# The update gate of a GRU recurrence as one product of 512 columns in place of two halves of 256

### What is the reference?

```python
def cell(h, x):                       # h, x: [64, 512]; W: [512, 1536]
    gi = x @ W_ih + b_ih
    gh = h @ W_hh + b_hh
    i_r, i_z, i_n = jnp.split(gi, 3, axis=-1)
    h_r, h_z, h_n = jnp.split(gh, 3, axis=-1)
    r = jax.nn.sigmoid(i_r + h_r)
    z = jax.nn.sigmoid(i_z + h_z)
    n = jnp.tanh(i_n + r * h_n)
    h_new = (1.0 - z) * n + z * h
    return (h_new, h_new)
...
x = x + gru(cond, x)                  # 64 steps, one after the other
x = x + transformer_block(x, cond)
```

### What does the change do?

Before, the update gate Z was two products. The first took columns 0 to 255 with 128 stationary columns (8 matmuls of 256 columns). The second took columns 256 to 511 with 64 stationary columns (12 matmuls of 256 columns: high state with both weight parts, low state with the high weights) and went to a spare half of the PSUM bank `ps_hT`; its sum needed one add from PSUM, straight into partitions 64 to 127 of `az`. After, Z is eight matmuls of 512 columns, as R and N are. `t_z`, `bias_z` and `gi_z` become 512 wide on 64 partitions; the copies of `gi_z` on ScalarE go from four of 64x256 to two of 64x512, and its bias adds on GpSimd from two of 128x256 to two of 64x512. On VectorE `t_z` goes from 64x256 to 64x512, and both adds into `az` now stand behind `an`.

```diff
-        gi_z = [sb(f"gi_z{d}", [P, HD]) for d in range(2)]
+        gi_z = [sb(f"gi_z{d}", [P, D]) for d in range(2)]
...
@@ gpsimd, add_bias
                 for d in range(2):
-                    if g == R:
-                        gi, bias = gi_r[d][B:2 * B, :], bias_r[B:2 * B, :]
+                    if g == N:
+                        gi, bias = gi_n[d][:], bias_n[:]
                     else:
-                        gi, bias = (gi_n[d][:], bias_n[:]) if g == N else (gi_z[d][:], bias_z[:])
+                        gi, bias = (gi_r if g == R else gi_z)[d][B:2 * B, :], (bias_r if g == R else bias_z)[B:2 * B, :]
                     last = nc.gpsimd.tensor_tensor(gi, gi, bias, ALU.add)
...
@@ scalar, take_gi
-                    if g == R:
-                        last = nc.scalar.copy(gi_r[d][B:2 * B, :], ps_gi[R][half, :])
+                    if g != N:
+                        last = nc.scalar.copy((gi_r if g == R else gi_z)[d][B:2 * B, :], ps_gi[g][half, :])
                         continue
                     for c in range(2):
-                        to = gi_n[d][fold(c)[0], :] if g == N else gi_z[d][fold(1 - c)[0], :]
-                        last = nc.scalar.copy(to, ps_gi[g][half, fold(c)[1]])
+                        last = nc.scalar.copy(gi_n[d][fold(c)[0], :], ps_gi[N][half, fold(c)[1]])
...
@@ vector
-                    dve.wait_ge(s_gate, 4 * s + 3)
+                    dve.wait_ge(s_gate, 3 * s + 3)
                     if d == 0:
                         dve.wait_ge(s_gi, 3 * p + 3)
-                    nc.vector.tensor_tensor(t_z[:], ps_z[0][B:2 * B, :], gi_z[d][B:2 * B, :], ALU.add)\
+                    nc.vector.tensor_tensor(t_z[:], ps_gate[Z][B:2 * B, :], gi_z[d][B:2 * B, :], ALU.add)\
                         .then_inc(s_tz, 1)
                     dve.wait_ge(s_r, s + 1)
                     dve.wait_ge(s_hn, s + 1)
                     nc.vector.tensor_tensor(m_t[:], hn[:], r_t[:], ALU.mult).then_inc(s_m, 1)
-                    dve.wait_ge(s_tz, s + 1)
-                    nc.vector.tensor_tensor(az[0:B, :], ps_z[0][0:B, :], t_z[:], ALU.add).then_inc(s_az, 1)
                     dve.wait_ge(s_m, s + 1)
                     nc.vector.tensor_tensor(an[:], m_t[:], gi_n[d][:], ALU.add).then_inc(s_an, 1)

-                    dve.wait_ge(s_gate, 4 * s + 4)
-                    nc.vector.tensor_tensor(az[B:2 * B, :], ps_z[1][0:B, :], gi_z[d][0:B, :], ALU.add)\
-                        .then_inc(s_az, 1)
+                    dve.wait_ge(s_tz, s + 1)
+                    for c in range(2):
+                        parts, cols = fold(c)
+                        done = nc.vector.tensor_tensor(az[parts, :], ps_gate[Z][0:B, cols], t_z[:, cols], ALU.add)
+                    done.then_inc(s_az, 1)
...
@@ tensor
-                    for g in (R, N):
-                        project_h(ps_gate[g][:], COL[g], D)
-                    project_h(ps_z[0], COL[Z], HD)
-
-                    for k in range(KC):
-                        for n, (rows, w) in enumerate(((0, whh_hi), (0, whh_lo), (B, whh_hi))):
-                            last_z = nc.tensor.matmul(ps_z[1][0:B, :], hT[:, k, rows:rows + B],
-                                                      w[:, k, COL[Z] + HD:COL[Z] + D],
-                                                      start=(k == 0 and n == 0), stop=(k == KC - 1 and n == 2))
-                    last_z.then_inc(s_gate, 1)
+                    for g in (R, N, Z):
+                        project_h(g)
```

More of the change, by code:

```diff
@@ L66, in recurrence @@
         bias_r, bias_r_hh = sb("bias_r", [P, D]), sb("bias_r_hh", [P, D])
-        bias_z, bias_z_hh = sb("bias_z", [P, HD]), sb("bias_z_hh", [P, HD])
+        bias_z, bias_z_hh = sb("bias_z", [P, D]), sb("bias_z_hh", [P, D])
         bias_n = sb("bias_n", [P, HD])
@@ L76, in recurrence @@
         gi_n = [sb(f"gi_n{d}", [P, HD]) for d in range(2)]
-        gi_z = [sb(f"gi_z{d}", [P, HD]) for d in range(2)]
-        t_r, t_n, t_z = sb("t_r", [B, D]), sb("t_n", [B, D]), sb("t_z", [B, HD])
+        gi_z = [sb(f"gi_z{d}", [P, D]) for d in range(2)]
+        t_r, t_n, t_z = sb("t_r", [B, D]), sb("t_n", [B, D]), sb("t_z", [B, D])
         x_res = [sb(f"x_res{d}", [P, HD]) for d in range(2)]
@@ L130, in recurrence @@
         condT_v = condT[:].rearrange("p (c i) b -> p i c b", c=2)
-        ps_z = [ps_gate[Z][:, 0:HD], ps_hT[:, HD:D]]
         block = ctx.enter_context(nc.Block())
@@ L206, in _ @@
             pool.wait_ge(s_bias, 2)
-            pool.wait_ge(s_bias_in, 9 * 16)
+            pool.wait_ge(s_bias_in, 7 * 16)
             for g in (R, N, Z):
@@ L240, in _ @@
             act.dma_start(bias_hn[:], b_hh[2 * D:].partition_broadcast(P)).then_inc(s_bias_in, 16)
+            act.dma_start(bias_z[:], b_ih[D:2 * D].partition_broadcast(P)).then_inc(s_bias_in, 16)
+            act.dma_start(bias_z_hh[:], b_hh[D:2 * D].partition_broadcast(P)).then_inc(s_bias_in, 16)
             for c in range(2):
[L242 to L245, removed]
+                first = COL[N] + c * HD
+                act.dma_start(bias_n[fold(c)[0], :], b_ih[first:first + HD].partition_broadcast(B)).then_inc(s_bias_in, 16)
             def take_hT():
@@ L308, in body @@
                     nc.scalar.activation(n_t[:], an[:], ACT.Tanh).then_inc(s_n, 1)
-                    act.wait_ge(s_az, 2 * s + 2)
+                    act.wait_ge(s_az, s + 1)
                     nc.scalar.activation(z_t[:], az[:], ACT.Sigmoid).then_inc(s_z, 1)
@@ L352, in _ @@
                                         ALU.subtract).then_inc(s_wlo, 1)
-            dve.wait_ge(s_bias_in, 9 * 16)
+            dve.wait_ge(s_bias_in, 7 * 16)
             for bias, more in ((bias_r, bias_r_hh), (bias_z, bias_z_hh)):
@@ L362, in body @@
                         take_xT_lo()
-                    dve.wait_ge(s_gate, 4 * s + 1)
+                    dve.wait_ge(s_gate, 3 * s + 1)
                     if d == 0:
@@ L373, in body @@
                     done.then_inc(s_ar, 1)
-                    dve.wait_ge(s_gate, 4 * s + 2)
+                    dve.wait_ge(s_gate, 3 * s + 2)
                     nc.vector.tensor_tensor(t_n[:], ps_gate[N][B:2 * B, :], bias_hn[B:2 * B, :], ALU.add)\
@@ L443, in project_x, with project_h @@
                     last.then_inc(s_gi_mm, 1)
-            def project_h(to, col, cols):
+            def project_h(g):
                 for k in range(KC):
                     for n, w in enumerate((whh_hi, whh_lo)):
-                        last = nc.tensor.matmul(to, hT[:, k, :], w[:, k, col:col + cols],
+                        last = nc.tensor.matmul(ps_gate[g][:], hT[:, k, :], w[:, k, COL[g]:COL[g] + D],
                                                 start=(k == 0 and n == 0), stop=(k == KC - 1 and n == 1))
```

### What does the profiler show before the change?

The page is one execution under the profiler, slowest core; times in us unless marked ns, Lnnn a source line. Parts: engine busy times, 40 slices in busy tenths (PEclk is TensorE's granted clock), DMA queues, the critical chain, the costliest instruction groups (busy, mean ns, idle before and its releaser), DMA issues.

```text
span 3413.8 us, 49807 instructions
## 1 busy us (share of the span) xinstructions
PE 3179.9 (93%) x16912; PEld 2613.6 (77%) x16912; DVE 1780.3 (52%) x3136; ACT 956.3 (28%) x1651; POOL 471.6 (14%) x537
## 2 busy tenths in 40 slices
PE   6999999996999989989999799999998999999799
PEld 5777877775888867878888587788876878888687
DVE  5666667665433455554343645434355463434743
ACT  3333333332232322232222222223222223223221
POOL 1332333220000030020001203000021030000302
PEclk9999999998999999999999999999999999999999
DMA  6111111114011122231111214112112151111212
GB/s 191 32 36 35 36 32 35 35 28 113 27 40 52 53 59 65 78 112 53 41 43 56 65 50 132 52 46 65 52 41 66 55 152 41 32 46 56 68 57 83
DMA packets 130951, 205.77 MB, mean 60 GB/s; under 512 B 24944, under 2 KB 41840, under 8 KB 130800
## 3 DMA queue, kind: packets, MB, share of 16 engines
q1 hardware_dynamic: 113568, 193.64, 18.7%
q10 hardware_dynamic: 17232, 10.14, 1.2%
HBM read 178.30 MB, written 25.43 MB: 60 GB/s over the span
## 4 chain that ended last, share of the span: by engine, by line
PE 34%; issue 27%; DVE 8%; POOL 5%; ACT 1%; DVEq 1%; DMA 0%; POOLq 0%; ACTq 0%; SPq 0%
PE ps_p L1226 16%; PE ps_o L1226 9%; PE ps_v L1226 5%; PE ps_pv L1293 2%; PE ps_s L1278 1%; POOL st L1004 1%; PE ps_pt L1285 1%; DVE v L1135 1%; POOL x L988 1%; DVE pr L1156 1%; POOL st L999 1%; DVE sc L1144 1%; DVE row_sum L1148 1%; ACT ex L1067 1%; POOL rstd L994 1%
## 5 line engine op out<-in xcount | busy, mean ns | idle before, releaser
L1226 PE MATMUL ps_p<-xnT_hi,wq_hi 128*128 128x512 f32 x1024 | 411.2, 402 | 17.6 <-DVE xnT_lo L1212 14.0
L1226 PE MATMUL ps_p<-xnT_lo,wq_hi 128*128 128x512 f32 x1024 | 403.6, 394 | 0.0
L1226 PE MATMUL ps_p<-xnT_hi,wq_lo 128*128 128x512 f32 x1024 | 403.6, 394 | 0.0
L1226 PEld LDWEIGHTS ps_p<-xnT_hi,wq_hi 128*128 128x128 f32 x1024 | 195.3, 191 | 61.4 <-issue 17.8
L1226 PE MATMUL ps_o<-wo_hi,at_hi 128*128 128x512 f32 x512 | 206.8, 404 | 22.9 <-DVE v L1135 18.7
L1226 PEld LDWEIGHTS ps_p<-xnT_hi,wq_lo 128*128 128x128 f32 x1024 | 195.2, 191 | 42.0
L1226 PEld LDWEIGHTS ps_p<-xnT_lo,wq_hi 128*128 128x128 f32 x1024 | 195.8, 191 | 38.8
L981 POOL TENSOR_TENSOR y<-y,gt 128x512 f32<-128x512 f32 x16 | 22.9, 1433 | 1405.5 <-DVE y L1169 1405.5
L1226 PE MATMUL ps_o<-wo_lo,at_hi 128*128 128x512 f32 x512 | 202.7, 396 | 0.0
L1063 ACT ACTIVATE v<-ps_p,f1b 128x512 f32<-128x512 f32 x128 | 88.0, 688 | 409.0 <-PE ps_p L1226 406.7
L1226 PE MATMUL ps_o<-wo_hi,at_lo 128*128 128x512 f32 x512 | 202.3, 395 | 0.0
(11 more groups left out here) (183 smaller groups left out, 7379.7 us busy)
## 6 DMA issues: line engine op xcount, KB each, us to landing
raw<-in_L_cond_qkv_w_dram SPq DMA_DIRECT2D x96, 512.0 KB, 3.7
raw<-in_L_cond_ffn_w_dram SPq DMA_DIRECT2D x64, 512.0 KB, 3.6
raw<-in_L_cond_out_w_dram SPq DMA_DIRECT2D x32, 512.0 KB, 3.7
x_res<-in_x_dram SPq DMA_DIRECT2D x128, 64.0 KB, 2.2
res_dram<-xh SPq DMA_DIRECT2D x128, 64.0 KB, 2.0
xr<-res_dram ACTq DMA_DIRECT2D x32, 256.0 KB, 3.8
gt<-gate_dram SPq DMA_DIRECT2D x64, 128.0 KB, 3.3
xr<-res_dram SPq DMA_DIRECT2D x32, 256.0 KB, 3.0
```

The costliest lines, as they stand in the source:

```text
L1226: last = nc.tensor.matmul(dst, a(ha, k), w(hw, k), start=(k == 0 and i == 0), stop=(k == KC - 1 and i == 2))
```

### What were the times without the change?

| what | us |
|---|---|
| kernel, median of three runs (lowest, highest) | 3416.66 (3413.46, 3417.14) |
| profiled execution, span | 3413.8 |
| TensorE busy in the span | 3179.9 (93%) |
| stretch from 120 to 400 us, inside the recurrence: TensorE, VectorE, ScalarE, GpSimd busy, of 280.0 | 267.19, 189.32, 95.17, 85.30 |
| granted TensorE clock in that stretch | 1.00 of full speed |

### Did it help?

Slower: a run takes 1.5% more time than it did.

The changed kernel took 3466.4 us, median of four runs (3464.27 to 3469.34), against 3415.4 us for the kernel before. The ratio is 1.0151, with a 95% interval of 1.0136 to 1.0165: slower by about 51 us. The prediction was 3465 us.

A forecast was written before the change was run, and what follows sets the result against it. The prediction took the loop of the state, not TensorE, to set the pace of the recurrence. Losses of 1.1 + 0.45 = 1.55 us per pair over about 31 pairs gave 48 us, for 3465 us, range 3444 to 3482.

The forecast's parts named there:

- The first loss: Steps with d = 0: GpSimd's wider bias adds of `gi_z` end later and delay `t_z`, moving the turn by 1.1 us.
- the second: Steps with d = 1: later Z, wider `t_z` and both adds behind `an`, less the add ahead, net about 0.45 us.
- the later Z: In the recurrence, Z is complete only at its end, about 0.2 us after VectorE is ready for `t_z`.
- the wider `t_z`: VectorE's `t_z` in the recurrence was to take 0.69 us for 0.42.
- the add gone from ahead of `an`: First add into `az` leaves the path ahead of `an`: a saving counted in the net 0.45 us with d = 1.
- TensorE's lighter load: 1024 of 5120 columns fewer per step, about 0.5 us: worth nothing with d = 1, at most 0.25 us with d = 0.
- The rival that would have made it faster: TensorE's queue binds in both steps: 0.5 us off each of 64 steps, 32 us, for 3385 us; chance of faster 0.03.

### Why the prediction came out right, and what it missed

The prediction was 3465 us, slower by 1.4%, from two losses in the recurrence: 1.1 us in each step with d = 0 and 0.45 us in each step with d = 1. Measured: 3466.4 us, 51 us slower. The first loss came as forecast, the second in its size alone, and a third, of TensorE's clock, was missed.

**The main cause: VectorE waits for GpSimd in every step with d = 0.** The prediction said that the bias adds of `gi_z`, widened from 128x256 to 64x512, would end after VectorE is ready for `t_z`, and would make this step 1.1 us longer. Measured: GpSimd's two adds take 2.54 us for 1.43, VectorE idles 0.98 us until GpSimd is done, and the step lasts 12.00 us for 10.88, 33.8 us over 30 steps. With `t_z` made to wait for its own half of `gi_z` alone, the step went to 11.36 us and the kernel from 3466.4 to 3440.1 us. So the wait itself is 0.64 of the 1.12 us, 19 us over 30 steps; behind it stand the later Z, the wider `t_z` and the second add into `az`. The folded shape had the same number of elements, but with twice the elements in each partition the two adds take 1.8 times as long. Two small errors cancelled here: the prediction priced the adds at 2.75 us, for 2.54 measured, and let them start 0.16 us sooner than before, where they start as late as before (4.47 us behind the split of `hT`, for 4.45), because they still stand right behind its adds of `gi_n`.

**The second cause: both adds into `az` behind `an`.** The prediction had the step with d = 1 at 0.45 us more, and it was 0.43 us (12.25 for 11.82), 13.2 us over 31 steps. The size was right by luck, for the account of it was wrong. The prediction booked the later Z and the wider `t_z` as costs and the add gone from ahead of `an` as a saving. In this step none of these counts, because GpSimd's adds of `gi_r` run beside `m_t` and `an` and set the end of `an`: `an` ends 0.30 us behind them in the kernel before (336.93 and 336.63) and 0.28 us behind them in the changed one (330.70 and 330.42). All 0.43 us are the first add, which now stands between `an` and the sigmoid together with the second. With it put back ahead of `an`, the step fell to 11.82 us, just that of before, though Z was still late and `t_z` still wide, and the kernel to 3446.3 us. In the step with d = 0, where nothing pins `an`, it brought 0.10 us.

The rows show `an`, two SBUF inputs of 128x256, at 0.42 us where GpSimd is idle and at 1.40 us where it adds, while adds with one input in PSUM keep their time beside it (`hn`, 0.85 us for its two adds in both steps). The Trainium skill, "SBUF — State Buffer", section "SBUF: two separate sides", says that VectorE operations with two SBUF inputs and GpSimd operations that read SBUF take a shared port pair by an exclusive lock for a whole instruction. By that rule `an` has to wait for GpSimd's second add, and the trace agrees: the end of `an` stays 0.28 to 0.30 us behind GpSimd's, whether `an` starts 0.90 us after `m_t` and takes 1.06 us, as with the add put back, or 0.55 us after it and takes 1.40 us.

**The step that was missed: TensorE's clock.** The prediction took TensorE's lighter load to be worth nothing in the steps that wait for `h`. It cost time instead. With TensorE idle up to 1.70 us ahead of a turn, for 0.73, the granted clock fell to 0.50, the level of 1.2 GHz, at the start of six of the 31 steps with d = 1, where a matmul of R follows the last at 0.43 us and not at 0.23; each such step was about 1.6 us longer, 9.5 us in all. With four unread matmuls a step in that idle time, as many columns as the change had taken away, no step was long, the clock stayed at 1.00 in the recurrence, and its last step began 9.7 us sooner. Why the clock falls in one pair and not in the next, with nearly the same idle time in both, is not shown. The Trainium skill, "TensorE: Matmul & The Clock Gate", section "What's actually happening", has the clock follow how busy TensorE has lately been. That the long steps went when only its idle time was filled agrees with this.

**Why the total still came within 2 us.** The 9.5 us of the clock are set off in the main by 3.8 us less ahead of the second step, 0.5 us in the last step with d = 0 and 3.0 us from there on, none of which the prediction had. That these nearly cancel is luck. The 3.0 us are within what that stretch, almost the same code, varies by from kernel to kernel (2642.0 to 2649.1 us without unread matmuls). The 3.8 us may be the change's doing: the first step ended at 50.3 to 51.7 us in every profile with the wide Z, and at 55.45 us in the one without. The steps themselves gave 47 us for the 48 forecast.

**The rival that would have made it faster** was that TensorE's queue binds, so that 0.5 us would come off each step. It failed with d = 0 as with d = 1: TensorE waits 1.46 and 1.70 us for `h`.

**What closes the sum.** With `t_z` waiting for its own half alone and the first add back ahead of `an`, and the change's single product kept, the kernel took 3419.6 us, 1.0018 times the kernel before (1.0009 to 1.0028): all but 4 to 6 of the 51 us are back. No step was long there, so the clock's share came back with them. What is left lies in the step with d = 0, 11.25 us for 10.88, over 30 steps 11 us; there the wait for the whole of Z (0.33 us) and the wider `t_z` (0.69 us for 0.42) are on the path, and `h` comes 0.54 us later behind the split of `hT`, of which about 0.25 us are covered because TensorE's queue was that late before. The two were not tried apart. Part of the 11 us is covered by the shorter first step and what follows the recurrence.

### What carries over to other kernels?

In a loop that carries a state, fewer TensorE columns are worth nothing where TensorE waits for the state, and a shape that suits TensorE can be paid for by the engines behind it: count the elements per partition of each of their operations, those of an engine off the path too, and ask what waits for them. Before moving an operation ahead of or behind another, look for what ends that other one: work ahead of an operation that another engine pins is free. Taking work from TensorE can also lower its clock, so look for single long steps beside the mean one.

### What did the runs show of the hardware that was not expected?

- The six long steps stand at regular distance, one in five pairs, about 122.8 us apart (124.5, 247.4, 370.2 us), with TensorE waiting 1.70 and 1.46 us for `h` in each pair. With waits of 1.27 and 1.37 us (only the first add back ahead of `an`) four steps were long, with 1.70 and 0.81 us (only the wait for one half of `gi_z`) the first one alone, with 1.27 and 0.70 us (both) none.
- Four unread matmuls a step in the recurrence made the same transformer code, long after them, 10 to 11 us slower, in two kernels (2655.3 and 2654.6 us for 2644.2 and 2644.1), in one stretch with 3.7 us for 1.1 in which TensorE waited for nothing that the profile shows. Among the kernels without them the same code varied too, from 2642.0 to 2649.1 us. A small gain in one stage should be read in that stage, not in the kernel's time. The cause stays open.
